# A graph network on one core: the node half of first_gate is done in mean_runs

### What does this kernel compute?

```python
def _res_gated_conv(x, Wk, Wq, Wv, Ws, b, src, dst, num_nodes):
    k, q, v = x @ Wk, x @ Wq, x @ Wv
    msg = jax.nn.sigmoid(k[dst] + q[src]) * v[src]
    agg = jax.ops.segment_sum(msg, dst, num_segments=num_nodes)
    return agg + x @ Ws + b

x = _layernorm(x + _L0_gnn_ref(...))          # first layer: weighted mean of the neighbours
h = _res_gated_conv(x, Wk1, Wq1, Wv1, Ws1, b1, src, dst, n)
h = jax.nn.relu(h @ Wl1 + bl1)
h = _res_gated_conv(h, Wk2, Wq2, Wv2, Ws2, b2, src, dst, n)
x = _layernorm(x + jax.nn.relu(h @ Wl2 + bl2))
```

### What was edited?

The node half of first_gate moves into mean_runs, where the rows that it reads are made; the store to attn_x moves with it. It now reads the node's row before spread_mean has overwritten rows of nodes with edges; second_gate overwrites the rows of these nodes in attn_x in any case.

- mean_runs: `two_node` is replaced by h_turns, h_copy, h_hide, h_relu, h_rows and h_keep: the first product is now taken transposed (as in n_hide), with Relu and a bias per partition, and turned back for h1_tab. z_multiply, z_add, z_squares, z_reduce, z_take_root, z_scale and store_z are the moved norm; z_add runs one step and z_scale two steps behind. The bank z_bank is new. `pay` goes from DVE to ACT and is four ACTIVATEs of 128x64 there, each scaled by a column of w_mean.
- first_gate: xn, the node stage, its loads and its store go. `same` is loaded in two halves with their own semaphores. turn, copy, produce, open_gate, locate and spread_near work two blocks ahead, weigh, add_up and mix one, the loads three, and index four. mix has a bank for each buffer. The table with Sigmoid is loaded once.
- over_pairs gets `head`: mean_runs writes out four blocks ahead of its loop on SP, DVE and ACT.

The core of the diff, mean_runs first, with the new order on each engine:

```diff
         def step(n, i, s, first, last):          # SP
                 store_wide(n, i, s)
                 if not fresh(n, 1):
                     store(n - 1, i + s - 1, 1 - s)
-                two_node.store(sp, st["h1_tab"], n, i, s, st["RUN"])
+                if not fresh(n):
+                    store_z(n - 2, i - 1, s)
+                store_h(n, i, s)
...
+            def z_add(n, i, s):
+                steps_z.turn(n)
+                dve.wait_ge(z_done, n + 1)
+                if not fresh(n):
+                    dve.wait_ge(z_finished, n - 1)
+                nc.vector.tensor_tensor(z[s][:], product_rows(z_bank), over_rows(rows[:, st["B_MIX2"], :]), ALU.add
+                                        ).then_inc(z_added, 1)
+                dve.wait_ge(z_added, n + 1)
+                nc.vector.scalar_tensor_tensor(out=z[s][:], in0=z[s][:], scalar=0.0, in1=one_node.out[s][:],
+                                               op0=ALU.max, op1=ALU.add).then_inc(z_used, 1)
+                dve.wait_ge(z_used, n + 1)
+                steps_z.then(nc.vector.reduce_sum(z_total[:], z[s][:], AX_X))
+                steps_z.then(nc.vector.tensor_scalar(z_centre[:], z_total[:], -1.0 / D, None, ALU.mult))
+                nc.vector.tensor_tensor(z[s][:], z[s][:], bcast(z_centre[:], D), ALU.add).then_inc(z_centred, 1)
...
             def step(n, i, s, first, last):      # DVE
                 more = there(n + 1, BLOCKS)
                 n_reduce(n)
-                if more:
-                    pay(*ahead(n, i, s, 1))
+                if not fresh(n):
+                    z_reduce(n - 2)
                 if not fresh(n, 1):
                     reduce(n - 1, 1 - s)
                 n_scale(n, i, s)
+                if not fresh(n):
+                    z_scale(n - 2, i - 1, s)
                 add(n, i, s)
                 if not fresh(n, 1):
                     scale(n - 1, i + s - 1, 1 - s)
                 if more:
                     scan(*ahead(n, i, s, 1))
                     n_add(*ahead(n, i, s, 1))
-                h_add(n, i, s)
+                if not fresh(n, 1):
+                    z_add(n - 1, i + s - 1, 1 - s)
...
+            def pay(n, i, s):                    # ACT
+                act.wait_ge(gathered[s], 128 * (i + 1))
+                hold(act, ph.passed)
+                for q in range(G):
+                    ins = nc.scalar.activation(ends[s][:, q, D:P], ends[s][:, q, D:P], ACT.Copy,
+                                               scale=st["w_mean"][:, bass.ds(n * G + q, 1)])
+                ins.then_inc(paid, 1)
...
                 n_root(n)                        # ACT, step
+                if not fresh(n):
+                    z_take_root(n - 2)
                 if more:
                     one_node.copy(act, n + 1, first_turn)
                 if not fresh(n, 1):
                     take_root(n - 1, i + s - 1, 1 - s)
                 if more:
+                    pay(*ahead(n, i, s, 1))
+                h_copy(n)
+                label(n, i, s)
+                widen(n, i, s)
+                if more:
                     copy(*ahead(n, i, s, 1))
-                label(n, i, s)
-                two_node.copy(act, n, second_turn)
-                widen(n, i, s)
+                h_relu(n)
                 squares(n, i, s)
                 if more:
                     n_squares(*ahead(n, i, s, 1))
-                h_relu(n, i, s)
+                h_keep(n, i, s)
+                if not fresh(n, 1):
+                    z_squares(n - 1, 1 - s)
...
             def step(n, i, s, first, last):      # PE
                 more = there(n + 1, BLOCKS)
                 mix(n, i, s)
                 if more:
                     first_turns(*ahead(n, i, s, 1))
+                h_turns(n, s)
+                if more:
                     turn(*ahead(n, i, s, 1))
-                two_node.turn(pe, n, s, one_node.out[s], second_turn, (one_node.finished, n + 1))
+                h_hide(n)
                 if more:
                     one_node.multiply(pe, n + 1, first_out, st["w_pair"][0][:])
-                two_node.multiply(pe, n, second_out, st["w_pair"][1][:])
+                h_rows(n)
+                z_multiply(n)
```

And first_gate, where only the new order is shown (the node half is gone from each engine):

```diff
+                if there(n + 3, BLOCKS):         # SP, step
+                    load_near(*ahead(n, i, s, 3))
+                    load_near_same(*ahead(n, i, s, 3))
                 sp.wait_ge(finished, n + 1)
                 hold(sp, ph.passed)
                 sp.dma_start(run_rows(st["h1_tab"], back(n)), flat(out[s][:])).then_inc(stored[s], 16)
+                if there(n + 3, BLOCKS):
+                    load_far_same(*ahead(n, i, s, 3))
...
                 if more:                         # DVE, step
                     weigh(*ahead(n, i, s, 1))
+                if there(n + 2, BLOCKS):
+                    spread_near(*ahead(n, i, s, 2))
+                if more:
                     add_up(*ahead(n, i, s, 1))
+                finish(n, i, s)
...
+                if there(n + 4, BLOCKS):         # ACT, step
+                    index(*ahead(n, i, s, 4))
                 if there(n + 2, BLOCKS):
+                    copy(*ahead(n, i, s, 2))
+                    open_gate(*ahead(n, i, s, 2))
+                    locate(*ahead(n, i, s, 2))
...
+                if there(n + 2, BLOCKS):         # PE, step
+                    turn(*ahead(n, i, s, 2))
+                    produce(*ahead(n, i, s, 2))
+                if there(n + 1, BLOCKS):
+                    mix(*ahead(n, i, s, 1))
```

More of the change, by code:

```diff
@@ L27, with over_pairs @@
 AX_X = mybir.AxisListType.X
[L30 to L36, removed]
+def over_pairs(eng, count, body, tail=4, head=2):
+    assert count % 2 == 0 and head % 2 == 0 and count >= tail + head
+    for n in range(head):
+        body(n, n // 2, n % 2, n < 2, False)
+    with eng.Fori(head // 2, (count - tail) // 2) as i:
         for s in (0, 1):
@@ L1183, in _ @@
                 load_same(s, 0, s)
-            over_pairs(sp, BLOCKS, step)
+            over_pairs(sp, BLOCKS, step, head=4)
             store(BLOCKS - 1, BLOCKS // 2 - 1, 1)
+            for s in (0, 1):
+                store_z(CHUNKS - 2 + s, CHUNKS // 2 - 1, s)
             for s in (0, 1):
@@ L1213, in _ @@
         def _(dve):
[L1214 to L1219, removed]
+            steps, steps_n, steps_z = Steps(dve, chain, 2), Steps(dve, n_chain, 1), Steps(dve, z_chain, 3)
             def scan(n, i, s):
@@ L1300, in step @@
                     n_add(*ahead(n, i, s, 1))
-                h_add(n, i, s)
-            pay(0, 0, 0)
+                if not fresh(n, 1):
+                    z_add(n - 1, i + s - 1, 1 - s)
             scan(0, 0, 0)
             n_add(0, 0, 0)
-            over_pairs(dve, BLOCKS, step)
+            over_pairs(dve, BLOCKS, step, head=4)
             reduce(BLOCKS - 1, 1)
+            z_reduce(CHUNKS - 2)
             scale(BLOCKS - 1, BLOCKS // 2 - 1, 1)
+            z_scale(CHUNKS - 2, CHUNKS // 2 - 1, 0)
+            z_add(CHUNKS - 1, CHUNKS // 2 - 1, 1)
+            z_reduce(CHUNKS - 1)
+            z_scale(CHUNKS - 1, CHUNKS // 2 - 1, 1)
         @block.scalar
@@ L1857, in n_reduce @@
-            def n_reduce(n):
-                dve.wait_ge(squared, n + 1)
-                nc.vector.reduce_sum(var[:], square[:], AX_X).then_inc(reduced, 1)
-            def n_scale(n, i, s):
-                dve.wait_ge(rooted, n + 1)
-                if not fresh(n):
-                    dve.wait_ge(node.stored[s], 16 * i)
-                steps_n.then(nc.vector.reciprocal(rstd[:], root[:]))
-                nc.vector.tensor_tensor(node.out[s][:], node.v[s][:], bcast(rstd[:], D), ALU.mult
-                                        ).then_inc(node.finished, 1)
-                steps_n.end()
@@ L1891, in _ @@
         def _(act):
+            act.preload_act_table_set("sigmoid_and_others")
             def index(n, i, s):
```

268 lines of the change are left out of this document (131 added, 137 removed).

### Where does the old version spend its time?

The page is one execution under the profiler, slowest core; times in us unless marked ns, Lnnn a source line. Parts: engine busy times, 40 slices in busy tenths (PEclk is TensorE's granted clock), DMA queues, the critical chain, the costliest instruction groups (busy, mean ns, idle before and its releaser), DMA issues. The chain is left out here.

```text
span 10252.0 us, 130277 instructions
## 1 busy us (share of the span) xinstructions
PE 5263.0 (51%) x23101; PEld 4314.3 (42%) x23101; DVE 6807.7 (66%) x16486; ACT 4236.8 (41%) x10018; POOL 6447.3 (63%) x6395
## 2 busy tenths in 40 slices
PE   4220036655445556444457677766666566662222
PEld 1000025554334444322246666666666554552222
DVE  5767755556876766666568888887999844443333
ACT  1668834443225555444444444443554433331111
POOL 1777757776763333577766666665555577777777
PEclk7555567775557777655556666666666666665555
DMA  3000024443224444333321111112233244442222
GB/s 131 8 23 7 7 82 125 124 126 81 49 61 96 97 97 96 86 83 87 86 56 38 38 38 38 38 37 61 97 98 100 86 137 135 136 136 62 62 61 50
DMA packets 925638, 782.87 MB, mean 76 GB/s; under 512 B 552196, under 2 KB 668234, under 8 KB 922154
## 3 DMA queue, kind: packets, MB, share of 16 engines
q1 hardware_dynamic: 737420, 614.98, 20.3%
q0 software_dynamic: 188160, 167.28, 9.0%
HBM read 484.03 MB, written 309.38 MB: 77 GB/s over the span
## 5 line engine op out<-in xcount | busy, mean ns | idle before, releaser
L2599 DVE CUSTOM_DVE_ANT_0 att_junk<-bank,att_away 128x512 f32<-128x512 f32 x1568 | 977.9, 683 | 119.9 <-PE bank L2779 106.7
L1045 POOL DMA_INDIRECT ga_ends<-x_tab,ga_src_i x392 | 389.2, 993 | 814.2 <-PE bank L1969 513.7
L996 PE MATMUL bank<-att_payload,att_match 128*128 128x68 f32 x3136 | 590.8, 369 | 197.2 <-issue 98.7
L996 PEld LDWEIGHTS bank<-att_payload,att_match 128*128 128x128 f32 x3136 | 579.0, 284 | 241.7 <-issue 241.7
L2538 POOL DMA_INDIRECT attn_tab<-att_new,att_put_i x392 | 386.4, 986 | 411.2 <-DVE att_new L2636 318.8
L472 POOL DMA_INDIRECT half_sorted<-ka_out_row,ka_put_i x392 | 397.1, 1013 | 283.1 <-ACT ka_put_i L605 168.6
L675 POOL DMA_INDIRECT edges<-kb_out_row,kb_put_i x392 | 423.4, 1080 | 154.5 <-issue 122.1
L3620 PE MATMUL bank<-ident,sb_pay 128*65 128x128 f32 x392 | 109.4, 433 | 747.4 <-DVE sb_pay L3507 747.4
L1483 POOL DMA_INDIRECT x_tab<-mb_run,mb_put_i x392 | 400.7, 1022 | 145.8 <-issue 97.8
L1045 POOL DMA_INDIRECT sa_ends<-x_tab,sa_dst_i x392 | 392.8, 1002 | 155.0 <-issue 139.7
L1045 POOL DMA_INDIRECT gb_ends<-h_tab,gb_src_i x392 | 384.9, 982 | 148.5 <-issue 118.5
(11 more groups left out here) (507 smaller groups left out, 20135.1 us busy)
## 6 DMA issues: line engine op xcount, KB each, us to landing
da_agg<-attn_tab SPq DMA_DIRECT2D x98, 288.0 KB, 2.9
attn_tab<-ka_attn_start SPq DMA_DIRECT2D x24, 1152.0 KB, 29.7
x_tab<-ma_wide SPq DMA_DIRECT2D x98, 260.0 KB
ma_xn<-in_x SPq DMA_DIRECT2D x98, 256.0 KB, 3.2
h_tab<-ma_n_out SPq DMA_DIRECT2D x98, 256.0 KB, 2.1
ga_same<-same_next SPq DMA_DIRECT2D x98, 256.0 KB
ga_xn<-x_tab SPq DMA_DIRECT2D x98, 256.0 KB, 5.0
attn_x<-ga_n_out SPq DMA_DIRECT2D x98, 256.0 KB
```

Source lines behind the costliest of these rows:

```text
L996: ins = self.nc.tensor.matmul(bank[:, u * w:(u + 1) * w], self.match[s][:, t, u * P:(u + 1) * P], self.payload[s][:, t, :], start=(t == 0) ...
L1045: nc.gpsimd.indirect_dma_start(dst, None, table, bass.IndirectOffsetOnAxis(ap=index[:, q:q + 1], axis=0)).then_inc(sem, 16)
L2599: ins = nc.vector.tensor_tensor_reduce(junk[h % 2][:, q, :], logit_t[h % 2][:], away[s][:, q, :], 1.0, -2.0 * BIG, ALU.subtract, ALU.max, ...
```

### How long did it take before?

| | us |
|---|---|
| median of 3 runs (lowest, highest) | 10251.23 (10248.47, 10264.71) |
| span of the profiled execution | 10252.0 |
| busy in it: PE | 5263.0 |
| DVE | 6807.7 |
| ACT | 4236.8 |
| POOL | 6447.3 |

### Did it help?

Faster: a run takes 3.3% less time than it did.

The changed kernel takes 9917.1 us (median; 9912.3 to 9933.5) where the kernel before took 10253.4 (10248.5 to 10264.7) beside it: a ratio of 0.967 [0.966, 0.969], 336 us less. The forecast was 9715, 538 less, and its range ended at 9895, 22 us short of the measured time. The direction was right; the gain was sized 1.6 times too large.

What follows compares the result with a forecast made beforehand. POOL's gather issue was taken to bound mean_runs, and a circle of waits through the node half first_gate. 10252 - 616 (first_gate) + 73 (mean_runs) + 6 (last block's tail) = 9715 us, range 9580 to 9895.

Steps and rivals of the forecast that it cites:

- first_gate, -616: first_gate without node work: the loop of one gather buffer sets a 6.0 us step, 616 us less (655 to 577).
- issue 4.69: first_gate's buffer loop: POOL issues a block's four gathers in 4.69 us, the last taking 0.94.
- the one named under "wrong": Sign against the forecast: gathers longer than 0.94 us beside the busier DVE.
- turn to locate 4.63: first_gate's buffer loop: turn, scan, produce, gate, locate and hops, clock midway between 1.2 and 2.4 GHz, 4.63 us.
- POOL's start 0.44: first_gate's buffer loop: from the end of the turn to POOL's next gather, 0.44 us.
- mean_runs, +73: mean_runs: a new loop through DVE, ACT and PE steps at 11.2 us, 73 us more (48 less to 210 more).
- the cover of pay: mean_runs: pay on ACT, 1.0 us, lies beside h_turns and costs nothing in the mean case, up to 1.15 when late.
- The tail: End of mean_runs: the last block's z_add, square, reduce, root, scale and store add 6 us (0 to 10).
- PE at 2.4 GHz in both: Rival for mean_runs and first_gate: shorter gaps keep PE at 2.4 GHz, 9603 us, down to 9555; chance 0.17.
- PE at 1.2 GHz in both: Rival for mean_runs and first_gate: PE runs at 1.2 GHz in both stages, 9891 us; chance 0.19.
- Taking turns: Rival for mean_runs: DVE and PE alternate instead of overlapping, step 21.1 us, 10685 us in all; chance 0.04.
- the buffers don't overlap: Rival for first_gate: the two gather buffers don't overlap, step 11.2 to 12.7 us, 10331 us in all; chance 0.02.

Runs made afterwards that it cites:

- e15: Changed kernel with first_gate working one block ahead, in the old order, still edges only and loads three blocks ahead; 9879.6 us.
- e1: Changed kernel with locate moved ahead of copy and open_gate on ACT in first_gate; 9773.3 us.
- e3: Changed kernel with weigh's product written back to PSUM in first_gate, so add_up's scan reads one SBUF operand instead of two; 9847.6 us.
- e2: Changed kernel with one_node.multiply of the next block ahead of h_hide in PE's order in mean_runs; 9840.7 us.
- e4: Changed kernel with first_turns' four transposes done four times over in mean_runs to keep PE busy; 9843.3 us.
- e6: Changed kernel with mean_runs' pay back on DVE as one multiplication between z_scale and add; 9872.4 us.
- e11: Changed kernel with mean_runs' index columns written a step earlier, right behind pay on ACT; 9865.0 us.
- e10: Changed kernel with twelve unused identity transposes ahead of the turn in every second step of first_gate; 9870.0 us.
- e13: Changed kernel with locate early, scan product in PSUM, multiply first, repeated first_turns, index columns early, plus six unused transposes between first_gate's turn and produce; 9588.3 us.

### Why was the prediction right and wrong?

**What bounded the kernel before** was read rightly: without the node half, first_gate's step went from 12.29 to 7.21, and e15 shows that the order two blocks ahead had no part in it. DVE's idle time at pay in mean_runs was room that could be used, and its price in that stage had the right sign.

**first_gate, -616, measured -500.** The loop was the right one (e1: take locate out of it, and 1.37 us go), but each of its terms was small:
- issue 4.69, measured 5.67. The price of a gather was taken from rows where DVE was doing something else. This is the step that failed first, and the one named under "wrong": gathers longer than 0.94 us. The 0.98 per pair are 48 us over 98 blocks; e3, which took the landing down with them, 48 to 66. The kernel before had the same two-operand scan, and long gathers too (65 that started beside n_scale's last multiplication took 1.21 us in the mean); but POOL was waiting while the scan ran: one gather of 392 began within it, 0.09 us behind its start, and took 0.94. After the change POOL issues beside it, 0.37 us behind its start in the pair shown.
- turn to locate 4.63 at the middle clock (3.85 to 5.41), measured 5.62. The granted clock was 0.55, not the middle: PE ran in short bursts, as second_gate does in the earlier trace rows, the row that I read and set aside. The rest, beyond 5.41, is hops: the scan starts 0.30 behind the turn (3511.25 + 0.74 to 3512.29), not 0.03.
- POOL's start 0.44, measured 0.79. The 0.44 was counted from the turn; here POOL starts behind locate on ACT.
- landing 2.17, measured 2.37, within its ends.

Together 2.52 us per pair too little, 1.26 per step. The range ended at 6.4, where only the clock stood at its upper bound: the landing stood at its mean, 2.17, and the issue was taken as fixed.

**mean_runs, +73, measured +144.** The loop was named rightly: DVE waits for multiply at n_add in all 98 blocks. DVE's and ACT's part was 6.31 in the mean against 6.59, PE's 5.63 against 4.63 (6.27 and 6.38 in the pair shown). Here the step that failed is the clock and the cover of pay. I let the clock rise again in the middle of h_hide, since it did so in the earlier trace rows; here, behind the same kind of idle stretch, it stayed at 0.50 up to 2016, and h_hide and multiply took 1.92 and 1.91. From the end of turn to n_add it was 3.17 in the mean, where 2.45 was forecast. And 0.45 (0.70 in the pair) is the wait for pay, estimated at 1.0 rightly (1.06) but assumed to be hidden beside h_turns in the mean case. That cover was gone, since h_turns and the landing came at about the same time, and ACT waited for the landing in 50 blocks. e2, e4, e6 and e11 show each of these terms in the step.

**By size**, estimated from these parts over 98 blocks: the largest miss is PE's clock, some 90 us (38 between turn and locate, 5.41 - 4.63 for two blocks; 71 behind turn in mean_runs, 3.17 - 2.45 for each; less 17 at its two transposes, 2.01 instead of 2.18). Then come the price of a gather, 48, pay's lost cover, 44, and POOL's start, 17; DVE's and ACT's part gave 27 back.

**The tail**, +6, is within the +9 of the stretch behind mean_runs. The stages behind first_gate moved by 5 us in 6030.

**The rivals.** PE at 2.4 GHz in both is refuted by 0.55 and 0.78. PE at 1.2 GHz in both gives 9891, near the measured time, and half of it is right: first_gate's 0.55 is nearly that level, and h_hide in mean_runs ran at it in every block. But the nearness is in part luck: mean_runs was at 0.78 and stepped at 11.9, not 12.6, and first_gate stepped at 7.21, beyond the 6.4 of that rival. Taking turns would have shown a step of 21; it was 11.91. That the buffers don't overlap would have shown 11.2 to 12.7 in first_gate.

### What carries over to other kernels?

When a change makes an engine busier or lets two engines meet, the price of an instruction read where it was alone is a lower bound: look at what the neighbour reads while it runs. When a matmul's clock lies between two levels, the row of a stage with the same pattern of bursts counts for more than a mean of the levels. And when a wait is removed, list what else stands in the same queue ahead of the release: here locate, 0.21 us long, stood behind open_gate, and so behind a matmul of 2.05, that it didn't need, and moving it by two lines gave 144 us, four tenths of what the whole change gave.

### What was not expected of the hardware?

- An indirect gather of POOL that starts while a DVE scan with both operands in SBUF is running ends 0.75 to 0.76 us behind the scan, so that it takes up to 1.69 us instead of 0.94 (48 of 48); when one operand of the same scan is in PSUM it takes 0.94 to 0.95 (82 of 82), and one that starts before the scan takes 0.94 to 0.96 (74 of 74).
- POOL needs 0.79 us from the end of locate to its next gather (3516.57 to 3517.36), against 0.30 between two gathers.
- Added transposes that nobody reads made the kernel faster, by 74 us (e4, 65 of them by the step of mean_runs), 47 (e10) and 52 (e13, beside other edits), and the granted clock of their stage rose from 0.78 to 0.94, from 0.55 to 0.67 and from 0.60 to 0.91.
